# A 4096-point Hadamard step split anew between TensorE and VectorE, and weight roundings put on ScalarE

**Profiler page.** One profiled execution on the slowest core, in us unless ns is written; L12 is line 12 of the kernel. 1 busy time (PEld: TensorE's weight loads), 2 busy tenths in 40 slices (PEclk: granted clock), 3 DMA queues, 4 the chain that ended last, 5 costly groups with the idle time before them and its releaser, 6 DMA issues.

```text
span 1203.3 us, 16380 instructions; the slowest of 8 cores (1189.4 to 1203.3 us)
## 1 busy us (share of the span) xinstructions
PE 1070.1 (89%) x5743; PEld 610.4 (51%) x5743; DVE 673.2 (56%) x877; ACT 568.7 (47%) x733; POOL 106.9 (9%) x195
## 2 busy tenths in 40 slices
PE   4577979999889987999599999999999799989995
PEld 1223978999879632444244444444444345434442
DVE  2333435776630331588644466699865798926355
ACT  0000432444520323699888877577455502248431
POOL 0100001111100001111111111000000100011000
PEclk9888989999899998999699999999999899999998
DMA  9999999899799999796399998664154731366124
GB/s 284 335 337 339 307 338 336 298 300 305 254 326 342 329 343 334 289 310 250 122 339 340 333 336 324 255 226 175 54 193 175 256 129 36 134 219 241 36 105 175
DMA packets 46721, 305.59 MB, mean 254 GB/s; under 512 B 5448, under 2 KB 5704, under 8 KB 19912
## 3 DMA queue, kind: packets, MB, share of 16 engines
q0 software_dynamic: 27504, 191.38, 46.5%
q1 hardware_dynamic: 19138, 113.17, 27.1%
HBM read 287.43 MB, written 17.63 MB: 254 GB/s over the span
## 4 chain that ended last, share of the span: by engine, by line
PE 53%; DMA 25%; DVE 8%; issue 6%; ACT 5%; SPq 3%; another core or an unknown queue 1%; DVEq 0%; ACTq 0%; POOL 0%; POOLq 0%
PE pb L995 14%; PE pb L948 11%; DMA mem<-wdn 9%; PE pb L964 6%; DMA mem<-wk_t 4%; DMA mem<-wq 4%; PE pb L803 3%; PE pb L710 3%; PE pb L823 3%; DMA mem<-wo 3%; DMA mem<-xr 3%; SPq L475 2%; PE pb L644 2%; PE pb L756 2%; PE pb L690 2%
## 5 line engine op out<-in xcount | busy, mean ns | idle before, releaser
L948 PE MATMUL pb<-mem 128*128 128x512 bf16 x1024 | 232.7, 384 | 11.4 <-ACT mem L1672 6.5
L995 PE MATMUL pb<-mem 128*128 128x512 fp8e4 x1024 | 228.6, 386 | 14.3 <-ACT mem L1780 6.7
L1033 DVE TENSOR_REDUCE mem<-mem 128x1 f32<-128x1792 f32 x64 | 128.1, 2016 | 147.8 <-DMA mem<-xr 147.8
L995 PEld LDWEIGHTS pb<-mem 128*128 128x128 bf16 x1024 | 101.2, 99 | 139.9 <-issue 24.6
L948 PEld LDWEIGHTS pb<-mem 128*128 128x128 fp8e4 x1024 | 99.8, 99 | 136.0 <-issue 23.6
L1672 ACT ACTIVATE mem<-mem 128x2048 fp8e4<-128x2048 f32 x64 | 126.9, 1994 | 62.2 <-DVE mem L1225 53.1
L1652 ACT ACTIVATE mem<-mem 128x2048 f32<-128x2048 f32 (+1 forms) x64 | 122.4, 1916 | 38.2 <-DMA mem<-wdn 21.7
L964 PE MATMUL pb<-mem 128*128 128x512 bf16 x512 | 115.6, 379 | 0.1
L644 PE MATMUL pb<-mem 128*104 128x512 f32 x128 | 67.5, 679 | 45.6 <-DMA mem<-wq 45.6
L1225 DVE TENSOR_SCALAR mem<-mem 128x2048 f32<-128x2048 f32 x64 | 81.5, 1282 | 29.0 <-DMA mem<-wdn 28.4
L1354 DVE CAST mem<-mem 128x512 bf16<-128x512 f32 x64 | 27.9, 435 | 106.5 <-ACT mem L1783 99.9
(11 more groups left out here) (160 smaller groups left out, 1225.3 us busy)
## 6 DMA issues: line engine op xcount, KB each, us to landing
mem<-wdn POOLq DMA_DIRECT2D x61, 1024.0 KB, 7.4
mem<-wup POOLq DMA_DIRECT2D x57, 1024.0 KB, 15.0
mem<-xr POOLq DMA_DIRECT2D x64, 896.0 KB, 14.4
mem<-wq SPq DMA_DIRECT2D x16, 1024.0 KB, 44.5
mem<-wk_t SPq DMA_DIRECT2D x16, 1024.0 KB, 23.9
mem<-wv SPq DMA_DIRECT2D x16, 1024.0 KB, 17.2
mem<-wo SPq DMA_DIRECT2D x16, 1024.0 KB, 25.1
mem<-xw_t SPq DMA_DIRECT2D x13, 640.0 KB, 11.8
```

Source lines behind the costliest of these rows:

```text
L948: mm = te.matmul(pb[b][:, :], upr[m % 3][:, c0:c0 + 128], xq[h][:, cc * 512:(cc + 1) * 512], start=(cc == 0), stop=(cc == NCH - 1))
L995: mm = te.matmul(pb[b][:, :], hq[t][:, fc * 128:(fc + 1) * 128], dn[q % 2][fc // 16][:, c0:c0 + 512], start=(fc == 0), stop=(fc == NFCH - 1))
L1033: v_x.up(ve.tensor_reduce(xpart[:, j:j + 1], slots[k][:, 0:XRW], AXL.X, AX.add), ("x", j))
```

**Timings so far.**

| what | value |
|---|---|
| median of the timed runs | 1223.64 us |
| the profiled execution | 1204.88 us |
| its span on the slowest core | 1203.3 us |
| TensorE matmul busy | 1070.1 us (89%) |
| VectorE busy | 673.2 us (56%) |
| ScalarE busy | 568.7 us (47%) |
| up stage, about | 587 to 941 us of the span |
| down stage, about | 941 to 1191 us of the span |
| from one tile's last rounding (L1429) to the next tile's, down stage | 1002.62 to 1023.51 us, 20.9 us |

**Task.**

```python
def hbitlinear(x, w, bits):
    xq = act_quant(fwht(x), bits)       # Hadamard transform, 8-bit per token
    wq = weight_quant(w)                # ternary: round(w / mean|w|), -1..1
    return jnp.einsum('bsd,fd->bsf', xq, wq)

x = _layernorm(x + attention(x))        # strided mask, 16 heads
h = hbitlinear(x, w_up, 8)              # 2048 -> 4096
h = jnp.square(jax.nn.relu(h))
x = _layernorm(x + hbitlinear(h, w_down, 8))   # fwht over 4096, 4096 -> 2048
```

**Patch.** Four things. TensorE's part of the second transform gets 128 points and a two-point step (256 columns a matmul; chunks 0 and 1 go to the left half of the bank, 2 and 3 to the right), and VectorE does the remaining steps in place in G, the difference first and then the sum as twice one less the difference. The squares stay in f32, scaled by 2^-7 before squaring; TensorE reads the upper 16 bits of each as bf16, and only the low part is written by VectorE, as f16. The rounding of down weight slices 10 to 31 (22 of 32) goes from VectorE to ScalarE. Buffers, slots and the plan of pieces follow: pieces 0 and 1 of a tile begin at step 20, the others at step 36; signs 0 to 9 lie in the up stage; block (1,6) is now before (0,7).

```diff
 order of the down blocks:
-    [(0, 4), (1, 4), (0, 5), (1, 5), (0, 6), (0, 7), (1, 6), (1, 7)] + \
+    [(0, 4), (1, 4), (0, 5), (1, 5), (0, 6), (1, 6), (0, 7), (1, 7)] + \
 had2:
     for j in range(4):
+        o = j // 2 * 256
         for ts in range(2):
-            src = (hh if ts == 0 else hl)[(n0 + j) % HL]
+            i = (n0 + j) % HL
+            src = (apx(hsb[i], 2 * c0 + 1, [[2, 128]]) if ts == 0
+                   else hl[i][:, c0:c0 + 128])
             mm = te.matmul(
-                pb[b][:, :], src[:, c0:c0 + 128],
-                hh4[:, j * 512:(j + 1) * 512],
-                start=(j + ts == 0), stop=(j + ts == 4))
+                pb[b][:, o:o + 256], src,
+                hh4[:, j % 2 * 512:j % 2 * 512 + 256],
+                start=(j % 2 + ts == 0), stop=(j % 2 + ts == 2))
 split:
-    v_f.up(ve.tensor_copy(hh[u % HL][:, :], rp[u % 2][:, :]))
-    ve.wait_ge(v_f.sem, v_f.n)
     v_f.up(ve.scalar_tensor_tensor(
-        hl[u % HL][:, :], rp[u % 2][:, :], 1.0, hh[u % HL][:, :],
+        hl[i][:, :], hs[i][:, :], 1.0,
+        apx(hsb[i], 1, [[2, 512]]),
         AX.bypass, AX.subtract), ("lo", u))
 piece:
+    def bottom(one, two):
+        v_f.up(ve.tensor_tensor(two, one, two, AX.subtract))
+    def top(one, two):
+        v_f.up(ve.scalar_tensor_tensor(one, one, 2.0, two,
+                                       AX.mult, AX.subtract))
     ...
-    if k == 0:
-        v_f.up(ve.tensor_tensor(tt, even, odd, AX.add))
-    elif k == 1:
-        v_f.up(ve.tensor_tensor(odd, even, odd, AX.subtract))
-    elif k == 2:
-        for o, op in ((0, AX.add), (1, AX.subtract)):
-            v_f.up(ve.tensor_tensor(
-                half(g, 0, 2048, o), half(TT, 0, 1024, 0),
-                half(TT, 0, 1024, 1), op))
+    if k in (0, 2):
+        one = apx(G[t], k * 1024, [[512, 4], [1, 256]])
+        two = apx(G[t], k * 1024 + 256, [[512, 4], [1, 256]])
+        bottom(one, two)
+        ve.wait_ge(v_f.sem, v_f.n)
+        top(one, two)
+    elif k in (1, 3):
+        o = (k - 1) * 1024
+        one = G[t][:, o:o + 1024]
+        two = G[t][:, o + 1024:o + 2048]
+        bottom(one, two)
+        ve.wait_ge(v_f.sem, v_f.n)
+        top(one, two)
     elif k == 4:
+        bottom(lo, hi)
     elif k == 5:
+        top(lo, hi)
     ...
 wsign:
-    k = place(sgn_slot(m, j))
-    se.wait_ge(v_w.sem, v_w["rnd", m, j])
+    s = sgn_slot(m, j)
+    k = place(s)
+    if m == 1 and j >= 10:
+        se.wait_ge(d_r[k].sem, d_r[k][s])
+        a_w.up(se.activation(slots[k][:, :], slots[k][:, :],
+                             ACT.Copy, bias=RND,
+                             scale=winv[:, 1:2]))
+        se.wait_ge(a_w.sem, a_w.n)
+    else:
+        se.wait_ge(v_w.sem, v_w["rnd", m, j])
```

More of the change, by code:

```diff
@@ L29 @@
 EPS = 1e-5
+HSH = 2.0 ** -7
 RND = 12582912.0
@@ L215, in build_program @@
                                   199680)
+        R7 = R6 + 192
         gsb = at(0, NCH * GW)
@@ L238, in build_program @@
         onesb = at(R6 + 4928, 128, BF16)
[L239 to L245, removed]
+        hh4 = at(R7 + 5952, 2048, BF16)
+        ident = at(R7 + 10048, 128)
+        ones = at(R7 + 10560, 128)
+        ident16 = at(R7 + 11072, 128, F16)
+        bkt = at(R7 + 11328, NH)
+        bvt = at(R7 + 11392, NH)
+        stats = at(R7 + 11456, 352)
         st_n = [0]
@@ L270, in build_program @@
         slots = early + [raw[1], raw[2], raw[0]] + \
-            [at(o, D) for o in (49152, 57344, 167936, 176128, 73728, 90112,
+            [at(o, D) for o in (49152, 57344, 167936, 176128, 106496,
                                 122880)]
@@ L291, in build_program @@
         hq16 = at(167936, DF, F16)
[L292 to L296, removed]
+        HL = 7
+        hs = [at(184320 + 2048 * i, 512) for i in range(HL)]
+        hsb = [at(184320 + 2048 * i, 1024, BF16) for i in range(HL)]
+        hl = [at(184320 + 2048 * HL + 1024 * i, 512, F16) for i in range(HL)]
         dn = [[at(o, 4 * D, F8) for o in pair]
-              for pair in ((106496, 122880), (73728, 90112))]
-        yo = [155648, 184320, 192512, 57344, 24576, 40960, 139264, 167936]
+              for pair in ((73728, 90112), (106496, 122880))]
+        yo = [155648, 184320, 192512, 57344, 24576, 40960, 8192, 167936]
         y = [at(o, D) for o in yo]
@@ L309, in build_program @@
         d_xt = [sig(f"d_xt{i}") for i in range(6)]
-        d_r = [sig(f"d_r{i}") for i in range(14)]
+        d_r = [sig(f"d_r{i}") for i in range(13)]
         d_bp = sig("d_bp")
@@ L378, in pieces_at @@
             return piece_plan.get(u, [])
[L380 to L391, removed]
         def downsum_at(u):
@@ L398, in signs_at, with flips_at @@
         def signs_at(u):
-            return [u - 52] if u >= 52 else []
-        KEEP0, KEEP1, PRE = 7, 3, 2
+            return [j for j in range(10) if 52 + j * 3 // 2 == u]
+        piece_us = (2.45, 2.45, 2.45, 2.45, 2.3, 2.3, 2.3, 2.3, 1.9, 1.3, 1.3)
+        piece_plan, flip_plan = {}, {}
+        todo = [(t, k) for t in range(4) for k in range(2)] + \
+            [(t, k) for t in range(4) for k in range(2, 11)]
+        room = 0.0
+        for u in range(20, NSTEP):
+            room += 4.3 - 0.7 * (u < NCK) - 1.3 * (u < 28) - \
+                1.3 * len(signs_at(u)) - \
+                1.4 * sum(g % 2 for t, g in blocks_at(u - 1))
+            while todo and room > 0 and u >= (20 if todo[0][1] < 2 else 36):
+                t, k = todo.pop(0)
+                piece_plan.setdefault(u, []).append((t, k))
+                room -= piece_us[k]
+                if k == 10:
+                    for i in range(4):
+                        flip_plan.setdefault(u + 1 + i // 2, []).append((t, i))
+            if not todo or u < 36:
+                room = min(room, 1.0)
+        assert not todo
+        def flips_at(u):
+            return flip_plan.get(u, [])
+        KEEP0, KEEP1, PRE = 7, 2, 2
         UP0 = 72 + 32 - KEEP0
@@ L431, in place @@
             if 30 <= s < 54:
-                return (13, 6, 4, 5)[(s - 30) % 4]
+                return (12, 6, 4, 5)[(s - 30) % 4]
             if s < 72 + PRE:
@@ L442, in place @@
             if s < DN0 + KEEP1:
-                return (5, 1, 3, 4, 5, 1, 3, 4, 5, 1, 3, 4, 1, 5, 11,
-                        12)[s - SUM1 - 16]
+                return (5, 10, 1, 3, 4, 5, 10, 1, 3, 4, 5, 10, 1, 3, 5,
+                        10)[s - SUM1 - 16]
             j = s - DN0
             if j < 20:
-                return (5, 11, 12, 5, 11, 12, 10, 5, 12, 9, 10, 5, 9, 10, 5,
-                        9, 7, 5, 1, 10)[j]
-            return (7, 5, 1)[(j - 20) % 3]
+                return (5, 10, 5, 10, 11, 5, 10, 11, 5, 10, 7, 5, 10, 7, 5,
+                        10, 7, 5, 4, 10)[j]
+            return (7, 5, 4)[(j - 20) % 3]
         def load_order():
@@ L461, in build_program @@
         place_free = {
-            DN0 + 6: (v_f, ("q", 3)), DN0 + 9: (p_f, ("t", 3, 3)),
-            DN0 + 16: (p_f, ("up", NCK - 1)), DN0 + 18: (v_f, ("fin", 4)),
-            DN0 + 19: (v_f, ("q", 7))}
+            DN0 + 10: (p_f, ("up", NCK - 1)), DN0 + 18: (v_f, ("q", 7))}
         downs = [(0, t) for t in range(4)] + [(1, t) for t in range(4)] + \
-            [(0, 4), (1, 4), (0, 5), (1, 5), (0, 6), (0, 7), (1, 6), (1, 7)] + \
+            [(0, 4), (1, 4), (0, 5), (1, 5), (0, 6), (1, 6), (0, 7), (1, 7)] + \
             [(2, t) for t in range(8)] + [(3, t) for t in range(8)]
@@ L561, in sync_prog @@
             own(3)
-            for t in range(5, NT):
-                sp.wait_ge(v_f.sem, v_f["fin", t])
-                own(t - 1)
+            for t, n in ((6, 4), (4, 5), (5, 6)):
+                sp.wait_ge(v_f.sem, v_f["q", n])
+                own(t)
             sp.wait_ge(p_f.sem, p_f["t", 7, 3])
@@ L602, in gpsimd_prog @@
                     gp.wait_ge(p_z.sem, p_z["f", NT - 1, 3])
-                elif k == 13:
+                elif k == 12:
                     gp.wait_ge(p_at.sem, p_at["w", 30])
-                elif k > 10:
-                    gp.wait_ge(v_f.sem, v_f["fin", k - 11])
+                elif k == 11:
+                    gp.wait_ge(v_f.sem, v_f["q", 2])
                 if s == 64 + PRE:
@@ L961, in had2 @@
                 for j in range(4):
+                    o = j // 2 * 256
                     for ts in range(2):
[L963 removed]
+                        i = (n0 + j) % HL
+                        src = (apx(hsb[i], 2 * c0 + 1, [[2, 128]]) if ts == 0
+                               else hl[i][:, c0:c0 + 128])
                         mm = te.matmul(
[L965 to L967 removed]
+                            pb[b][:, o:o + 256], src,
+                            hh4[:, j % 2 * 512:j % 2 * 512 + 256],
+                            start=(j % 2 + ts == 0), stop=(j % 2 + ts == 2))
                 p_f.up(mm, ("h", t, g))
[L969 removed]
+                seen_by[b] = ((a_f, ("g", t, g)) if g % 2 == 0
                               else (v_f, ("s1", t, g)))
@@ L1015, in tensor_prog @@
```

(106 more changed lines are left out.)

3 lines of the change are left out of this document (removed).

**Outcome.** The kernel now needs 1.8% more time.

The new kernel takes 1240.0 us (median of 11 runs) where the kernel before took 1219.7 us (median of 10). The ratio is 1.0176, 95% interval 1.0122 to 1.0229: slower, while whether by more than 2% is open. The medians are over all timed executions and the ratio over the fast ones, as in some executions of either kernel the cores of one die show a lower granted clock and take some per cent longer. The profiled execution took 1237.11 us.

What follows compares the result with a forecast made beforehand. TensorE, nearly always busy, was taken as the first bound, with DMA, ScalarE and VectorE limiting the gain. Up stage minus 36 and down stage plus 28 took 1223.6 to about 1214 us; predicted 1213 us, range 1193 to 1232.

Steps and rivals of the forecast that it cites:

- Transform matmuls with half the columns cost 58 us less of TensorE.: Both stages, TensorE nearly always busy: 512 transform matmuls with 256 columns instead of 512 cost about 58 us less.
- The first 32 steps fall from 174 to 155 us.: Up stage, first half: TensorE's step falls from 5.4 to 4.55 us, DMA and ScalarE's share don't shrink; minus 19 us.
- The second half gives 17 us, as VectorE then needs nearly the whole step.: Up stage, second half: VectorE loses the cast, gains four butterfly passes a tile, nearly fills the 4.55 us step; minus 17.
- Tile 7 comes late, about 14 us of stall.: Down stage: VectorE takes some 26 us a tile for tiles 4 to 7; tile 7 comes 18 us late, 14 stall.
- Rounding beside the sign on ScalarE, 4 us a slice, delays the third quarter by about 14 us.: Down stage, third weight quarter: eight slices take 31 us, two down blocks cover 15; with lost cover, about 14 us more.
- The lost block of cover: Down stage: the new block order takes one block of cover away, counted in the third quarter's about 14 us more.
- The sum.: Whole kernel: up stage minus 36, down stage plus 28, some 8 us less; from 1223.6 about 1214 us.
- The way to the other side: Up stage within 15 us of its old length, down stage losing 30 us: about 1238 us; slower by over 2%: 0.13.

**Why the prediction was wrong.**

The forecast was 1213 us, slightly faster, in a range of 1193 to 1232 us. The kernel became 1.8% slower. The main cause of the outcome lies in the down stage, which takes 34.3 us more (240.6 to 274.9 us from its first block to its last, block 31), while the up stage gives only 12.9 us. With one butterfly step of tiles 4 to 7 left out, the roundings of slices 16 to 31 on VectorE and the loads of slices 10 to 31 cut to an eighth, the down stage took 241.1 us, as before the change. So late tiles from VectorE, roundings on ScalarE and late loads make up the loss; the loads were full in the kernel before, and which part of the change made them late was not tried by itself.

- **"Transform matmuls with half the columns cost 58 us less of TensorE."** Nearly right as busy time: 115.6 us became 61.1. All of TensorE's busy time in the up stage fell by 42 us (337.1 to 295.0), as the up matmuls took 9 us longer (230.1 to 239.2) at a lower granted clock with more pauses. As elapsed time the halved columns were worth 18 us: with each of these matmuls issued twice, the up stage grew by 17.8 us, 3.4 in the first 32 steps and 13.6 in the next 20.
- **"The first 32 steps fall from 174 to 155 us."** This is the first step that failed: 169.2 us became 167.1, a gain of 2.1 us for the 19 in the sum (and 174 us was too high a start, being 32 full steps of TensorE's work). The forecast named the right limit, DMA at 340 GB/s, and missed its pace. A step loads 1 MB of up weights and half a MB of down weights and writes a quarter of a MB of finished weights back; 1.75 x 1.049 MB at 340 GB/s is 5.4 us, as long as TensorE's step had been. Some of the loads fall outside the 32 steps: the queues moved 55 MB in them before and 53.6 MB after, which at 340 GB/s takes 163 and 158 us; TensorE's work in them was 162 to 164 us before. The two limits lay on each other, so a page with TensorE busy for 29.5 of 30 us also had no room in the queues. With those loads of down weights cut to an eighth and all engine work kept, the 32 steps took 143.4 us. For the size of that limit, the Trainium skill, "DMA: Bandwidth & Descriptors", Specifications, gives some 358 GB/s from HBM for one core; an estimate from that figure is 5.1 us a step. The trace has 330 to 341 GB/s here, and the measured rate decides.
- **"The second half gives 17 us, as VectorE then needs nearly the whole step."** It gave 10.4. Steps 32 to 52 gave 16.3 us, more than their share; from step 52 on 5.9 us were lost again. Not VectorE's sum of work but its order held them: ReLU waited on ScalarE behind a sign, the sign for a rounding, the rounding on VectorE behind a transform piece. With VectorE's work on the weights put ahead of its transform pieces, this stretch took 66.1 us instead of 78.7, less than the 72.8 of the kernel before. The Trainium skill, "PSUM — Partial Sum Buffer", Engine vs sequencer instructions, has it that the queues of ScalarE and VectorE are strictly first in, first out. The trace agrees: in its chain a ReLU of 0.6 us on ScalarE comes only behind a sign that waits for a rounding of 1.2 us on VectorE.
- **"Tile 7 comes late, about 14 us of stall."** The mechanism was right: 26.9 us a tile where 26 were forecast and 20.9 measured before, and block 14 of the 32 starts 21.6 us later (137.8 against 116.2 us after block 0). The term was too small. With one butterfly step of tiles 4 to 7 left out, block 14 came 10.1 us earlier. Of the rest, 8.6 us lie in blocks 4 to 8 (29.4 to 38.0 us), and the forecast did not have them: the loads of the second quarter's slices land late (one 15.25 us after its slot was free), and ScalarE then rounds and signs what came. With small loads these blocks took 29.7 us, with full loads and no rounding 32.4 us. In the trace the signs that free the slots of these loads stand on ScalarE behind the copies of tile 3, whose last rounding on VectorE started 66 us ahead of down block 0 before the change and 3 us after its start now; no load was issued for 21 us. That this is what makes the loads late was not tried.
- **"Rounding beside the sign on ScalarE, 4 us a slice, delays the third quarter by about 14 us."** Right as measured: 4.0 us a slice, and block 16 to 17 took 12.6 us more. But with the roundings back on VectorE 19.5 of 24.9 us remained, because a ring stood behind: a sign frees a slot, the next load takes 7.5 us. With small loads and one butterfly step of tiles 4 to 7 left out as well it took 12.2 us. The lost block of cover, which the forecast named too, is part of this: with the old order of the blocks (roundings on VectorE, the step left out) block 16 to 17 took 16.2 us instead of 19.1. In sum the order was neutral, as blocks 12 to 17 took 55.0 us against 55.2.
- **The sum.** Forecast minus 36 and plus 28, measured minus 12.9 and plus 34.3. (Minus 8 from 1223.6 us is 1215.6 and not 1213 or 1214; this changes nothing.) The way to the other side that was named, an up stage within 15 us of its old length and a down stage 30 us longer, is what happened. Its time, 1238 us, was left outside the range that was given.

What stays open: whether the loads of slices 10 to 31 cost what they do because of the number of slots (the load plan gives slices 8 to 15 three where it gave four, slices 16 to 23 four as before), their place or the moment at which the first of them may start. Neither more slots nor an earlier tile 3 was tried. Matmuls at a lower granted clock are 8 us of the down stage's 34 (busy time 227.6 to 235.4 us); they go with the pauses, as with the three causes taken away the busy time was 225.6 us.

**What to carry to other kernels.**

Before work is taken from an engine that is busy all the time, work out the pace of every other resource in that stage in the same unit, here bytes in a step over the measured rate; two limits can lie on each other, and the profile shows only that both are full. When a stage's buffers are planned anew, follow the loads: here blocks 4 to 8 and 16 to 17 of the down stage waited longer for late loads (38.0 us against 29.7 with small loads, 19.1 against 12.2) with the engines' work the same. And on engines that work in order, put the short instruction that another engine waits for ahead of the long one that nobody does.

**What the runs showed of the hardware.**

- A 256-column matmul took 119 ns of busy time (61.1 us over 512), a little over half of a 512-column one's 226, although a weight load stood beside each.
- Cores running the same instructions came to the up stage at different times in the changed kernel's profile: cores 2 and 3 at 597.5 and 600.0 us, the other six between 576 and 585 us. On core 3 the granted clock was 0.79 to 0.83 long before the first step whose work was changed, and TensorE was busy nearly all the time (windows, core 3, changed kernel):

```profile
400.00:450.00 50.00, 50.00 (x115) 20.22 (x115) 20.06 (x27) 17.61 (x24) 3.70 (x7) 0.83 1.00 337
450.00:500.00 50.00, 44.67 (x127) 16.97 (x126) 9.86 (x16) 18.95 (x23) 4.20 (x8) 0.79 0.83 290
500.00:550.00 50.00, 50.00 (x214) 18.79 (x213) 39.16 (x57) 45.10 (x57) 7.89 (x15) 0.81 0.88 295
550.00:575.00 25.00, 25.00 (x116) 10.25 (x115) 20.23 (x30) 23.36 (x31) 2.63 (x5) 0.81 0.73 252
```

In the kernel before, the same core had 0.97, 0.93, 1.00 and 0.97 in these stretches; in the changed kernel core 2 had 0.83, 0.79, 0.81 and 0.81, and cores 0 and 1 of the same die 0.93 to 1.00 up to 550 us. Since a kernel's time is that of its slowest core, such cores move it by 12 us and more here, and stage times from the start of a stage are the better measure of a change.
